# Layer 1 of a graph network: the squares of delta are summed by ACT and DVE, ACT applies the edge weights, and the cross products take delta as stationary

**Trace summary.** How to read it: one execution, slowest core, us unless ns; L and a number is a source line. 1 busy time by engine, 2 the same in 40 slices (tenths; PEclk the granted TensorE clock), 3 DMA queues, 4 the chain that set the end, 5 groups by cost and what they waited for, 6 DMA issues and landing times. The chain is left out here.

```text
span 1753.5 us, 27391 instructions
## 1 busy us (share of the span) xinstructions
PE 1353.9 (77%) x7117; PEld 1040.8 (59%) x7117; DVE 1352.1 (77%) x5730; ACT 851.2 (49%) x2253; POOL 1112.4 (63%) x1198
## 2 busy tenths in 40 slices
PE   1778867877877584581999999999999557877883
PEld 0555545655655474571777777777778446655662
DVE  6458667686686996982788888888899829899884
ACT  1466666544554563360333433333334316777774
POOL 3766766777777777775647676777776535544540
PEclk9888878899998555555999999999999769888885
DMA  3666767866765694462334444444434147878772
GB/s 103 200 206 216 223 196 247 264 213 209 226 213 167 213 336 154 142 218 66 91 96 137 133 140 135 137 137 137 136 114 145 61 154 237 276 258 280 264 256 87
DMA packets 215601, 316.65 MB, mean 181 GB/s; under 512 B 27002, under 2 KB 131782, under 8 KB 215472
## 3 DMA queue, kind: packets, MB, share of 16 engines
q1 hardware_dynamic: 169496, 207.29, 38.2%
q0 software_dynamic: 31488, 56.69, 10.7%
q10 hardware_dynamic: 14488, 51.22, 7.4%
HBM read 168.82 MB, written 154.13 MB: 184 GB/s over the span
## 5 line engine op out<-in xcount | busy, mean ns | idle before, releaser
L674 POOL DMA_INDIRECT gathered_f<-in_x,gather_idx x392 | 372.9, 951 | 171.4 <-issue 109.1
L1402 PE MATMUL ps_p_g<-bases_sb_g,gathered_t_g 128*128 128x384 f32 (+1 forms) x1176 | 376.7, 457 | 1.4 <-ACT gathered_t_g L1474 0.8
L1402 PEld LDWEIGHTS ps_p_g<-bases_sb_g,gathered_t_g 128*128 128x128 f32 x1176 | 208.6, 192 | 109.8 <-DVE odd_g L1634 8.5
L1319 POOL DMA_INDIRECT delta_table<-rows,scatter_idx x197 | 199.5, 1013 | 113.7 <-issue 57.5
L2021 POOL TENSOR_TENSOR rows<-rows,a_all_o 128x256 f32<-128x256 f32 x196 | 143.2, 763 | 170.9 <-DMA rows<-delta_table 147.3
L1634 DVE SCALAR_TENSOR_TENSOR even_g<-ps_p_g,coef,even_g 128x128 f32<-128x128 f32 x588 | 200.8, 341 | 65.5 <-ACT odd_g L1482 64.8
L1334 POOL DMA_INDIRECT gathered_g<-x_table,gather_idx x196 | 190.5, 972 | 93.2 <-issue 56.4
L683 POOL DMA_INDIRECT x_table<-rows,scatter_idx x197 | 202.0, 1026 | 65.1 <-issue 62.2
L1481 ACT ACTIVATE even_g<-ps_p_g,coef 128x128 f32<-128x128 f32 x196 | 72.0, 367 | 275.8 <-PE ps_p_g L1402 230.4
L1634 DVE SCALAR_TENSOR_TENSOR odd_g<-ps_p_g,coef,odd_g 128x128 f32<-128x128 f32 x588 | 198.9, 338 | 0.5 <-PE ps_p_g L1402 0.5
L781 PE MATMUL ps_t_f<-ident,gathered_f 128*128 128x128 f32 x392 | 68.3, 301 | 134.6 <-DMA gathered_f<-in_x,gather_idx 125.7
(11 more groups left out here) (350 smaller groups left out, 2960.3 us busy)
## 6 DMA issues: line engine op xcount, KB each, us to landing
sums_table<-rows SPq DMA_DIRECT2D x98, 256.0 KB
xin_f<-in_x SPq DMA_DIRECT2D x48, 512.0 KB, 4.5
x_table<-xin_f ACTq DMA_DIRECT2D x48, 512.0 KB
delta_table<-rows SPq DMA_DIRECT2D x48, 512.0 KB
xg_g<-x_table SPq DMA_DIRECT2D x48, 512.0 KB
rows<-x_table SPq DMA_DIRECT2D x48, 512.0 KB, 4.8
rows<-delta_table SPq DMA_DIRECT2D x48, 512.0 KB, 6.6
out<-rows ACTq DMA_DIRECT2D x48, 512.0 KB
```

Source lines behind the costliest of these rows:

```text
L674: nc.gpsimd.indirect_dma_start(out=ends[:, s, e, j, :], out_offset=None, in_=m["x"][:, :], in_offset=bass.IndirectOffsetOnAxis(ap=gather_i ...
L1319: nc.gpsimd.indirect_dma_start(out=m["delta_table"][:, :], out_offset=bass.IndirectOffsetOnAxis(ap=scatter_idx[:, col:col + 1], axis=0), i ...
L1402: mm(ps_p[:, j % 2, k, 0:b - a], ends_t[:, i % 2, j * P:(j + 1) * P], bases_sb[:, a:b], start=True, stop=True).then_inc(based[k][j % 2], 1)
```

**Timings so far.**

| | us |
|---|---|
| median of 3 runs (lowest to highest) | 1757.31 (1752.41 to 1763.57) |
| the profiled execution | 1755.36 |
| its span in the profile | 1753.5 |

**Task.**

```python
W = jnp.einsum('rb,bio->rio', w_rel_coef, w_bases)
xr = jnp.einsum('ni,rio->nro', x, W)
src_r = xr[edge_src, edge_rel]
dst_r = xr[edge_dst, edge_rel]
score = (src_r + dst_r) @ att_l_w[0]
...
e = ex / denom[edge_dst]
accum = jax.ops.segment_sum(e[:, None] * src_r, edge_dst, num_segments=n)
ft = accum * norm
ft = ft + w_bias + x @ w_loop
mu = jnp.mean(ft, axis=0)
var = jnp.mean((ft - mu) ** 2, axis=0)
ft = bn_gamma * (ft - mu) / jnp.sqrt(var + EPS) + bn_beta
return jax.nn.relu(ft)
```

**Change tried.**

`ps_dd` shrinks from 129 columns to one. ACT squares the masked group (128x512) into `squares`, DVE adds it to `square_sum` (128x512), and at the end PE sums `square_sum` over the partitions by four products with a column of ones. The product x-by-delta takes delta as the stationary operand and x (with a column of ones, which yields delta's column sums) as the moving one, so `xd_sb` comes out transposed and `centre` turns it back with a product. The multiplication of `rows` by the weights, one DVE instruction per group, becomes four ACT instructions, one per column, ahead of each chain step.

```diff
@@ -1277,14 +1277,16 @@
         tmp = sb("tmp", [P, 2 * P])
         tail = sb("tail", [P, D])
         head = sb("head", [P, D])
-        xd = sb("xd", [P, 4, G, D])
-        delta = sb("delta", [P, 4, G, D + 1])
+        xd = sb("xd", [P, 4, G, D + 1])
+        delta = sb("delta", [P, 4, G, D])
+        squares = sb("squares", [P, 4, G, D])
+        square_sum = sb("square_sum", [P, G, D])
         xg = sb("xg", [P, 2, CH, D + 1])
 
         ps_t = ps("ps_t", [P, G * P])
         ps_p = ps("ps_p", [P, 2, 3, 512])
         ps_x = ps("ps_x", [P, 512])
-        ps_xd, ps_dd, ps_g = ps_x[:, 0:D], ps_x[:, D:2 * D + 1], ps_x[:, 2 * D + 1:3 * D + 2]
+        ps_xd, ps_dd, ps_g = ps_x[:, 0:D + 1], ps_x[:, D + 1:D + 2], ps_x[:, D + 2:2 * D + 3]
         ps_o = ps_p[:, 1, 2, :]
 
         fetched, turned, turned_sb, score_done, begun, row_done = (
@@ -1299,6 +1301,14 @@
             "mine", "all", "part", "part_exp", "scaled", "carried", "head", "fix", "stats", "sent"))
         block = c.enter_context(nc.Block())
         fix4 = NG % 4
+        squared, weighed, s_square_sum = sem("squared"), sem("weighed"), sem("square_sum")
+
+        def rows_of(i, j):
+
+            work = [(g, k) for g in SUMS_AT.get(i, ()) for k in range(G)]
+            share = len(work) // G
+            return work[share * j:share * (j + 1)]
+
         part_of = [0, 3 * D, 6 * D, BASES * D + BASES]
 
         def product(j, b):
@@ -1375,7 +1385,7 @@
                 for g in SUMS_AT.get(i - 2, ()):
                     keep(g)
             sp.wait_ge(used[fix4], NG // 4)
-            sp.dma_start(xd[:, fix4, 0, :], m["xd_kept"][1][:, T, :]).then_inc(xd_in[fix4], 16)
+            sp.dma_start(xd[:, fix4, 0, 0:D], m["xd_kept"][1][:, T, :]).then_inc(xd_in[fix4], 16)
 
         @block.tensor
         def _(pe):
@@ -1419,13 +1429,12 @@
                 pe.wait_ge(xd_in[s4], 16 * (g // 4 + 1))
                 pe.wait_ge(masked[s4], g // 4 + 1)
                 for j in range(n):
-                    add(ps_xd, xd[:, s4, j, :], delta[:, s4, j, 0:D])
-                    last = add(ps_dd, delta[:, s4, j, 0:D], delta[:, s4, j, :])
+                    last = add(ps_xd, delta[:, s4, j, :], xd[:, s4, j, :])
                 last.then_inc(used[s4], 1)
 
             def zeros(start):
-                out = ps_x[:, 0:3 * D + 2]
-                return mm(out, ident[:, :], rows[:, 0, 0:1].to_broadcast([P, 3 * D + 2]), start=start,
+                out = ps_x[:, 0:2 * D + 3]
+                return mm(out, ident[:, :], rows[:, 0, 0:1].to_broadcast([P, 2 * D + 3]), start=start,
                           stop=not start, skip_group_check=True)
 
             def gather_parts(n):
@@ -1463,6 +1472,9 @@
             pe.wait_ge(s_scaled, 1)
             mm(ps_t[:, 3 * P:4 * P], m["carried_by"][:, :], tail[:, :], start=True, stop=True).then_inc(s_carried, 1)
             products(NG, 1)
+            pe.wait_ge(s_square_sum, NG + 2)
+            for j in range(G):
+                add(ps_dd, square_sum[:, j, :], m["ones_col"][:, :])
             zeros(False).then_inc(s_stats, 1)
 
         @block.scalar
@@ -1488,10 +1500,22 @@
                     if g >= 4:
                         act.wait_ge(used[s4], g // 4)
                     act.wait_ge(summed, G * (g + 1))
-                nc.scalar.activation(delta[:, s4, j, 0:D], rows[:, 1 + t, :], ACT.Copy, scale=m["valid"][:, t:t + 1])
+                last = nc.scalar.activation(delta[:, s4, j, :], rows[:, 1 + t, :], ACT.Copy, scale=m["valid"][:, t:t + 1])
                 if j == G - 1:
-                    nc.scalar.activation(delta[:, s4, :, D], m["valid"][:, G * g:G * g + G], ACT.Copy)\
-                        .then_inc(masked[s4], 1)
+                    last.then_inc(masked[s4], 1)
+                    act.wait_ge(masked[s4], g // 4 + 1)
+                    if g >= 4:
+                        act.wait_ge(s_square_sum, g - 2)
+                    nc.scalar.activation(squares[:, s4, :, :], delta[:, s4, :, :], ACT.Square).then_inc(squared, 1)
+
+            def weigh(g, j):
+                t = G * g + j
+                if j == 0:
+                    act.wait_ge(s_weights, piece_of(g) + 1)
+                    for k in range(2):
+                        act.wait_ge(row_done[k], (G // 2) * (g + 1))
+                nc.scalar.activation(rows[:, 1 + t, :], rows[:, 1 + t, :], ACT.Copy, scale=weight[:, t:t + 1])\
+                    .then_inc(weighed, 1)
 
             def masks(i):
                 return [(g, j) for g in SUMS_AT.get(i, ()) for j in range(G)]
@@ -1509,6 +1533,8 @@
                     if j == G // 2 and i + 1 < NG:
                         turned_out(i + 1)
                     begin(i, j)
+                    for g, k in rows_of(i, j):
+                        weigh(g, k)
                     if j == 2 and i in PIECE_ENDS:
                         grown_exp(PIECE_ENDS.index(i))
                     for g, k in work[share * j:share * (j + 1)]:
@@ -1516,6 +1542,9 @@
             for g, k in masks(NG - 1):
                 mask(g, k)
             grown_exp(NC - 1)
+            for g in SUMS_AT.get(NG, ()):
+                for j in range(G):
+                    weigh(g, j)
             act.wait_ge(s_part, 1)
             nc.scalar.activation(part[:, :], part[:, :], ACT.Exp).then_inc(s_part_exp, 1)
             for g, k in masks(NG):
@@ -1612,18 +1641,16 @@
                 link(nc.vector.reciprocal(part[:, :], whole[:, 1, :]))
                 link(tt(part[:, :], own[:, :], part[:, :], ALU.mult))
 
-            def weigh(g):
-                for k in range(2):
-                    dve.wait_ge(row_done[k], (G // 2) * (g + 1))
-                mine_ = turn_of(g)
-                return mark(tt(mine_, mine_, weight[:, G * g:G * g + G].unsqueeze(2).to_broadcast([P, G, D]), ALU.mult))
-
-            def chain(g, j, weighed):
+            def add_squares(g):
+                dve.wait_ge(squared, g + 1)
+                dve.wait_ge(s_square_sum, g + 1)
+                tt(square_sum[:, :, :], square_sum[:, :, :], squares[:, g % 4, :, :], ALU.add).then_inc(s_square_sum, 1)
+
+            def chain(g, j):
                 t = G * g + j
                 if t > 0:
                     dve.wait_ge(summed, t)
-                if j == 0:
-                    mark.wait(weighed)
+                dve.wait_ge(weighed, t + 1)
                 n = PIECE_FROM.index(g) if j == 0 and g in PIECE_FROM else 0
                 by = handed[:, n:n + 1] if n > 0 else m["cont"][:, t:t + 1]
                 stt(rows[:, 1 + t, :], rows[:, t, :], by, rows[:, 1 + t, :], ALU.mult, ALU.add).then_inc(summed, 1)
@@ -1651,9 +1678,6 @@
                 s = i % 2
                 if i - 1 in PIECE_ENDS:
                     weights_end(PIECE_ENDS.index(i - 1))
-                work = [(g, j) for g in SUMS_AT.get(i, ()) for j in range(G)]
-                share = len(work) // G
-                weighed = {}
                 for j in range(G):
                     n, t = i * (G // 2) + j // 2, G * i + j
                     dve.wait_ge(begun[j % 2], n + 1)
@@ -1664,17 +1688,17 @@
                         join(i, j - 1)
                     elif i > 0:
                         join(i - 1, G - 1)
-                    if j == 0:
-                        for g in SUMS_AT.get(i, ()):
-                            weighed[g] = weigh(g)
                     dve.wait_ge(p_free[0][j % 2], n + 1)
                     four = mark(add(i, j, 4))
                     mark.wait(three)
                     add(i, j, 5).then_inc(p_free[1][j % 2], 1)
                     if j == 0 and i > 0:
                         picked = pick(i - 1)
-                    for g, k in work[share * j:share * (j + 1)]:
-                        chain(g, k, weighed[g])
+                    for g, k in rows_of(i, j):
+                        chain(g, k)
+                    if j == G - 1:
+                        for g in SUMS_AT.get(i - 2, ()):
+                            add_squares(g)
                     dve.wait_ge(based[2][j % 2], n + 1)
                     mark.wait(four)
                     mark(add(i, j, 6))
@@ -1689,6 +1713,9 @@
 
             logits_at = {}
             cp(bases_sb[:, BASES * D:BASES * D + BASES], m["base_att"][:, :])
+            nc.vector.memset(square_sum[:, :, :], 0.0).then_inc(s_square_sum, 1)
+            for k in range(4):
+                nc.vector.memset(xd[:, k, :, D:D + 1], 1.0)
             nc.vector.memset(xg[:, 0, :, D:D + 1], 1.0)
             nc.vector.memset(xg[:, 1, :, D:D + 1], 1.0).then_inc(s_ones, 1)
             opening()
@@ -1701,21 +1728,26 @@
             weights_end(NC - 1)
             across()
             for g in SUMS_AT.get(NG, ()):
-                weighed = weigh(g)
                 for j in range(G):
-                    chain(g, j, weighed)
+                    chain(g, j)
             across_end()
             dve.wait_ge(summed, T)
             ts(tail[:, :], rows[:, T, :], part[:, 1:2], None, ALU.mult).then_inc(s_scaled, 1)
```

(34 more changed lines are left out.)

**Effect.** Faster: a run takes 1.4% less time than it did.

| | us |
|---|---|
| before, median of 4 runs (lowest to highest) | 1754.86 (1750.8 to 1763.57) |
| after, median of 4 runs (lowest to highest) | 1728.42 (1726.04 to 1733.64) |
| ratio after to before (95% interval) | 0.9859 (0.9836 to 0.9882) |
| profiled execution after, and its span | 1726.04, 1724.3 |

A forecast was written before the change was run, and what follows sets the result against it. The prediction took PE to set the loop's pace: 26 us from one-group turns plus 8 from two-group turns, less 4 at the end, is 30 us, giving 1728 us, between 1714 and 1747; faster by over 1%: 0.74.

The forecast's parts named there:

- turns with one group of four columns: In the loop, about 33 turns with one group gain 0.8 us each, 26 us.
- The price of a product: At the start of a turn, eight products with delta take 1.79 us, 0.22 each; four go, 0.9 us a turn.
- DVE's even trade: In each turn DVE swaps a 0.68 us multiplication for a same-size addition; about 1.3 us idle covers PE's 0.9.
- ACT's late mask: In each turn ACT, 39% busy, has room for four 0.40 us scalings and a square, but the last mask comes later.
- The turns with two groups: In the loop, seven turns with two groups gain 1.1 us each, 8 us, with DVE nearly full there.
- The end: After the loop, some 4 us given back: last groups' weights on ACT, added row's squares, partition sum, one more centring product.
- POOL as the limit: Rival in the loop: POOL holds turns at 10.4 us, 40 turns gain 0.3 each, ending at 1749 us; no separate chance.
- POOL's lead: In the loop POOL runs turns ahead; its lead should pay most of the difference between its 10.4 us and PE's 10.05.

**Why the prediction was right.**

**The main cause.** The time fell from 1754.86 to 1728.42 us because PE set the pace of the loop and 196 float32 products of 129 columns were taken off it (168 of them in the loop). Taken out of the kernel before, with nothing in their place (its variance then lacks them), the products gave 1727.27 us; as many, of 128 columns, put back into the changed kernel gave 1755.47 us. What ACT and DVE do in their place is not free: with the squares on ACT and DVE and the weights left on DVE the kernel took 1737.27 us, 10.0 us more, and ACT's weighting gives 8.8 us of that back.

The prediction was 1728 us: 30 us off the 1757.31 us then known, from a sum of 26 us in turns with one group of four columns, 8 us in turns with two and 4 us given back at the end. By the medians of the comparison the gain was 26.4 us; that the time itself was hit within 0.4 us is luck, as the median before came out 2.5 us lower, at 1754.86 us, with one more run. The profiled pair gave 29.2 us. The mechanism was right, and the sum nearly so, but not in all of its terms.

**The price of a product, right.** The prediction took 0.22 us from eight products in 1.79 us. With the products gone and the weights still on DVE a turn fell from 10.95 to 10.06 us, 0.89 for four. The Trainium skill, "FP8 and Floating Point Precision", section "TensorE Precision Notes", says that true float32 takes four passes through the array. The trace fits it: at the full granted clock, 2.4 GHz, the 0.22 us of a product are about 4.1 periods for each of its 129 columns. The trace shows a product as two instructions 0.11 us apart; how many passes each of them makes is not shown by any run.

**DVE's even trade, right.** The prediction said that DVE gives a multiplication of 128x512 for an addition of the same size, and that its idle time covers the shorter turn. The multiplication took 684 ns and the addition takes 685 ns; DVE rose from 87% to 94% busy and a common turn still ends on PE. The Trainium skill, "VectorE: DVE Perf Modes", section "The TRN2 errata", gives (N+151)/0.96 ns for a float32 `tensor_tensor` addition, 691 ns at 512 elements, and the trace agrees within 1%.

**ACT's late mask, right and small.** The prediction said that ACT has room for four scalings and a square of 0.6 us a turn, and that the last mask of a group comes later behind a scaling. The square took 0.63 us and ACT went from 39% to 58% busy. With ACT weighing, a one-group turn of the changed kernel is 10.14 us, and with DVE weighing 10.06 us; on the kernel before, ACT's weighing made it 11.13 instead of 10.95 us. So the common turn gained 0.81 us, the 0.8 that the prediction used. The sum over the 35 turns from 8 to 42, by ACT's starts in the two traces, went from 391.2 to 363.4 us, 27.8 us against the 26 forecast.

**The turns with two groups, mis-sized.** The prediction had seven such turns at 1.1 us, 8 us. The kernel's plan has five, 43, 44, 45, 47 and 48. The turns 43 to 47 went from 63.6 to 60.0 us, 3.6 us, and the last one, 48, gave 1.1 us more. Busy times of exactly that stretch, first of the kernel before, then of the changed one:

```profile
1302.28:1365.87 63.59, 61.53 (x349) 48.03 (x348) 59.08 (x244) 25.70 (x86) 40.24 (x40) 1.00 0.39 120
```

```profile
1270.90:1330.87 59.97, 55.69 (x285) 40.93 (x284) 58.27 (x244) 39.77 (x122) 45.96 (x47) 1.00 0.47 145
```

PE was busy 97% and is now 93%, DVE was 93% and is now 97%: with two groups to chain, two additions of squares and the piece weights in a turn, DVE is the limit there. The squares are not what holds these turns: with the products simply out, and DVE weighing as before, they took 60.2 us. The turn before the last even went from 12.07 to 13.32 us.

**The end, mis-sized, with the wrong sign for one part.** The prediction let the end give back 4 us, and put the weights of the last groups in four ACT steps among the costs. In the profiled pair, from the loop's last scaling to the end of the centring the kernel took 62.8 us before and 63.2 us after, 0.4 us more. The squares do cost: with them moved off PE but the weights left on DVE the stretch from the loop to `gram_sb` was 3.2 us longer than with the products simply out. Of the centring, with its one more product, 0.3 us more (21.9 and 22.2) is within what it varies. ACT's weights of the last groups are a small gain and not a cost; on the changed kernel they shorten this stretch from 42.0 to 41.0 us: ACT applies them while DVE still makes the last piece's weights and the maxima across partitions, and DVE then runs the last chains without them. DVE's timeline in the kernel before, from the weighting of the first of the last three groups on:

```profile
1390.49 0.69 DVE L1619 TENSOR_TENSOR rows<-rows,att 128x512 f32<-128x512 f32 x1
1391.29 0.35 DVE L1629 SCALAR_TENSOR_TENSOR rows<-rows,handed_g 128x128 f32<-128x128 f32 x1
1391.67 1.13 DVE L1629 SCALAR_TENSOR_TENSOR rows<-rows,cont 128x128 f32<-128x128 f32 x3
1392.72 0.68 DVE L1619 TENSOR_TENSOR rows<-rows,att 128x512 f32<-128x512 f32 x1
1393.51 1.57 DVE L1629 SCALAR_TENSOR_TENSOR rows<-rows,cont 128x128 f32<-128x128 f32 x4
1395.15 0.69 DVE L1619 TENSOR_TENSOR rows<-rows,att 128x512 f32<-128x512 f32 x1
1395.95 0.35 DVE L1629 SCALAR_TENSOR_TENSOR rows<-rows,handed_g 128x128 f32<-128x128 f32 x1
1396.34 1.13 DVE L1629 SCALAR_TENSOR_TENSOR rows<-rows,cont 128x128 f32<-128x128 f32 x3
```

and in the changed kernel:

```profile
1355.08 0.35 DVE L1656 SCALAR_TENSOR_TENSOR rows<-rows,handed_g 128x128 f32<-128x128 f32 x1
1355.47 2.68 DVE L1656 SCALAR_TENSOR_TENSOR rows<-rows,cont 128x128 f32<-128x128 f32 x7
1358.18 0.35 DVE L1656 SCALAR_TENSOR_TENSOR rows<-rows,handed_g 128x128 f32<-128x128 f32 x1
1358.57 1.13 DVE L1656 SCALAR_TENSOR_TENSOR rows<-rows,cont 128x128 f32<-128x128 f32 x3
```

The three groups took 7.0 us (1390.49 to 1397.47) and take 4.6 us (1355.08 to 1359.70). But the kernel's end does not wait for the whole chain. As soon as the first of the three groups is summed, POOL starts to scatter their twelve columns, one after the other, and only behind them it gathers `head`, the sums carried from one partition to the next, for which DVE then waits. The first scatter and the gather in the kernel before:

```profile
1393.59 0.98 POOL L1319 DMA_INDIRECT delta_table<-rows,scatter_idx  x1 [7.79 <-DVE rows L1629]
...
1410.82 0.99 POOL L1343 DMA_INDIRECT head_g<-sums_table,head_idx  x1 [2.02 <-DMA sums_table<-rows]
```

and in the changed kernel:

```profile
1357.39 0.98 POOL L1329 DMA_INDIRECT delta_table<-rows,scatter_idx  x1 [7.61 <-DVE rows L1656]
...
1363.68 4.66 DVE L1647 TENSOR_TENSOR square_sum_g<-square_sum_g,squares_g 128x512 f32<-128x512 f32 x6
...
1365.53 1.29 POOL L1329 DMA_INDIRECT delta_table<-rows,scatter_idx  x1 [0.31 <-issue]
...
1373.86 0.99 POOL L1353 DMA_INDIRECT head_g<-sums_table,head_idx  x1 [0.30 <-issue]
```

From DVE's first step to the first scatter it was 3.1 us and is 2.3 us: of the 2.4 us, 0.8 reach the end. From there to the gather it was 17.2 us and is 16.5 us, for two reasons. The kernel before waited 2.02 us for the landing of the last sums in `sums_table`; their stores stood in SP's queue behind a load that waited for PE's products with delta. With the products simply out that wait is gone and the stretch is 15.5 us, so the products gave 1.7 us here as well. And three scatters, of 0.98 us otherwise, took 1.28, 1.29 and 1.29 us while DVE made the last six additions of squares one after the other (1363.68 to 1368.34), which took 1.0 us back. Two more parts of the squares' price are the last addition ahead of the weights, 0.7 us, and, behind the gather, the square of the added row and the sum over partitions: from `head`'s arrival to `gram_sb` it was 3.7 us and is 4.8 us.

So the terms that missed nearly cancel: 1.8 us too little in the turns with one group, 3.3 us too much in those from 43 on, and 3.6 us too much given back at the end make a gain of some 32 us from the loop and the end. The phases whose code the change leaves as it was, or nearly so, took 2.7 us of it back in the profiled pair.

**What the parts are worth in the loop.** From the first to the last scaling the kernel before took 537.7 us. Taking the products out gave 507.2 us. Adding the squares on ACT and DVE, weights still on DVE, made it 513.6 us, and moving the weights to ACT as well made it 505.4 us. So the squares cost 6.4 us and ACT's weighting gives 8.2 us back; alone, on the kernel before, the weighting was worth 2.0 us in the loop and its ratio, 0.9979 (0.9953 to 1.0005), doesn't exclude no effect. It pays once the products are gone and DVE is near its limit. Each length of the loop is from one profiled execution.

**POOL as the limit: reached, and paid from its lead.** The strongest way to no gain was that POOL would hold turns at 10.4 us (its eight indirect DMAs, at the scatter's 1.01 + 0.31 us that the prediction used, are even 10.6). It did not hold them: common turns of 10.06 us ran. Part of the room are the turns in which a piece's weights are made: in the changed kernel two turns of seven take 10.5 and 12.0 us, so that the mean turn is 10.45 us. The rest is POOL's lead, as the prediction said. From 900 to 1300 us POOL's wait for DVE's sums went from 25.8 to 3.4 us, and its busy time and issue are 154.7 + 43.5 + 147.1 + 43.6 = 388.9 of 400 us; it issued 295 DMAs, enough for 36.9 turns, while the loop went through 38. Its first gather for turn 20 started 43.5 us before ACT began that turn, and that for turn 40 only 38.4 us. The lead outlasted the loop: POOL stood idle for 7.6 us ahead of the last twelve scatters. A further shortening of the loop would spend the lead faster; that was not tried.

**What to carry to other kernels.**

Price work by the engine that sets the pace in that very stretch: 0.22 us of PE time a product was worth its full price in turns that ended on PE, and little in turns where another engine was 97% busy. Moving work onto a lighter engine can pay nothing alone and several microseconds once the first limit is lifted, so test such parts together and apart. Look at the queue that the moved work joins, and at the one that comes behind it: a scaling put ahead of a mask that PE waits for took back 0.08 us of each turn, and the same kind of scaling moved off DVE's last chains shortened them by 2.4 us, of which POOL's twelve scatters behind the first group let only 0.8 us through.

**What the runs showed of the hardware that was not expected.**

**Additions on DVE and indirect DMAs of POOL.** In each of the three kernels that add the squares on DVE, the last six additions of 128x512 run back to back for 4.7 us, and the three scatters of POOL that start meanwhile took 1.27 to 1.46 us where nearly all others around them took 0.98. In the three kernels without these additions none of the last twelve scatters took over 1.10 us. In the loop it is the same: in the changed kernel, from 900 to 1300 us, the 36 indirect DMAs that overlapped such an addition took 1.27 us on average and the other 259 took 0.99 us. What slows them is not shown.

**The clock in `output`.** `output` is the same code in all six kernels, but took 313.6 to 321.0 us in the profiled executions. Its mean granted TensorE clock went with it, as the stretches of `output` show for the kernel with the weights back on DVE, and for the changed kernel:

```profile
1417.90:1731.40 313.50, 222.13 (x1266) 168.65 (x1266) 259.76 (x933) 216.56 (x538) 148.73 (x196) 0.84 0.72 240
```

```profile
1403.30:1724.00 320.70, 238.38 (x1266) 182.82 (x1266) 254.02 (x932) 216.75 (x537) 144.19 (x196) 0.78 0.68 234
```

The clock was 0.84 and 0.78 of full speed, PE's busy time 222.13 and 238.38 us for the same number of instructions. In this phase the clock alternates between its two levels, 1.2 and 2.4 GHz (in the changed kernel 0.50 from 1400 to 1410 us of the span and 0.98 from 1410 to 1420), and PE is idle for a quarter of the time, in the changed kernel 49.2 us of it in waits for ACT's copy of the transposed x. Three others of the six had 0.81 at 314.5, 316.9 and 319.9 us, and the last one 0.79 at 320.2 us, so the clock is not all of it, and which is cause and which effect stays open. It was not tried to hold the clock there.
